# Attention over values: four column groups as two heads times two sets of query tiles

### Which function is being tuned?

```python
# x: (4, 1024, 256); 16 heads of width 16; all in float32
xn = _layernorm(x, axis=-1)
x = x + attention(xn, w_in, w_out) + local_layers(xn, ...)   # two layers of local attention and feed-forward

def attention(x, w_in, w_out):
    q, k, v = split_heads(x @ w_in.T)
    scores = einsum('bhqd,bhkd->bhqk', q / sqrt(D), k)
    scores = where(causal, scores, -inf)
    attn = softmax(scores, axis=-1)
    out = einsum('bhqk,bhkd->bhqd', attn, v)
    return join_heads(out) @ w_out.T
```

### What does the change do?

The four column groups of `ps_o` now hold two heads times two sets of query tiles, (0, 3, 4, 7) and (1, 2, 5, 6), so that all 1024 queries of a pair have their place in the bank at once. There are no partial sums, and the bank is copied once to a pair. The values' matmuls follow tile by tile, two tiles (`LAG`) behind the scores, with up to 256 columns each; where the two query tiles of a set aren't next to one another, the moving operand is read with a stride. Turning the output is four transposes, and moves from after tile 5 to after tile 4. The order of the tiles in the second pass changes, and with it the order of the masks on GpSimd. The three banks of `ps_t` stay.

```diff
-SECOND_PASS = (((0, 0),), ((1, 0), (3, 0)), ((2, 0), (6, 1)), ((0, 1),), ((1, 1),), ((2, 1),), ((3, 1),), ((4, 1),), ((5, 1), (7, 1)))
+SECOND_PASS = (((0, 0),), ((0, 1),), ((1, 0), (3, 0)), ((1, 1),), ((2, 0), (6, 1)), ((2, 1),), ((3, 1),), ((4, 1),), ((5, 1), (7, 1)))
-MASKED = [0, 1, 2, 7, 8]
+MASKED = [0, 2, 4, 7, 8]
+COLUMN_TILES = ((0, 3, 4, 7), (1, 2, 5, 6))
+LAG = 2
...
+def columns_of(kt, a, c):
+    tiles = [t for t in COLUMN_TILES[c] if on_diagonal(t, a) and t >= kt]
+    return tiles, 2 * a + (tiles[0] != COLUMN_TILES[c][2 * a]) if tiles else 0
...
-    return {"tile": (2 * n + (0, 2, 3)[n // 3], 2 * n + 1 + (0, 2, 3)[n // 3]), "maxima": (6,), "output": (14,)}[kind]
+    shift = 0 if n < 3 else 2 if n < 5 else 3
+    return {"tile": (2 * n + shift, 2 * n + 1 + shift), "maxima": (6,), "output": (12,)}[kind]
...
             def turn_output(i, j):
-                pe.wait_ge(sums_ready, 2 * number(i, j) + 2)
-                for t in range(KT):
-                    rows = slice(0, 2 * VW if t == 0 else P)
-                    mm = pe.matmul(ps_t[:, bank_of("output"), t * 2 * VW:(t + 1) * 2 * VW],
-                                   sums[j % 2][rows, t // CT, t % CT * P:(t % CT + 1) * P], fold[rows, :], start=True, stop=True)
+                pe.wait_ge(sums_ready, number(i, j) + 1)
+                for c in range(CT):
+                    mm = pe.transpose(ps_t[:, bank_of("output"), c * P:(c + 1) * P], sums[j % 2][:, c * P:(c + 1) * P], ident[:])
                 mm.then_inc(out_turned, 1)
...
-            def weighted(i, j, group):
+            def weighted(i, j, n):
                 u = number(i, j)
-                if group == "near":
+                if n == 0:
                     pe.wait_ge(v_ready, u + 1)
                     if not is_zero(u):
-                        pe.wait_ge(sums_ready, 2 * u)
-                if group == "far":
-                    pe.wait_ge(sums_ready, 2 * u + 1)
...
-                for part, partial, lo, cols in WEIGHTED[group]:
-                    n, start, at = PLACE[part]
-                    first = at + part[1] * CHUNK + lo - start
-                    for h in range(2):
-                        g = 2 * partial + h
-                        mm = pe.matmul(ps_o[g * VW:(g + 1) * VW, lo:lo + cols], vs[j][:, h, part[0], :],
-                                       buffer_of(j, n)[:, h, first:first + cols], start=part in STARTS, stop=part in STOPS)
...
+                for (kt, a), lo, cols, at in SECOND_PASS[n]:
+                    for c in range(2):
+                        tiles, place = columns_of(kt, a, c)
+                        if not tiles:
+                            continue
+                        first, step_ = at + tiles[0] * P - lo, (tiles[-1] - tiles[0]) * P
+                        for h in range(2):
+                            g = 2 * c + h
+                            held = buffer_of(j, n)[:, h, first:first + step_ + P]
+                            if step_ > P:
+                                held = held.rearrange("p (t n) -> p t n", n=P)[:, ::step_ // P, :]
+                            mm = pe.matmul(ps_o[g * VW:(g + 1) * VW, place * P:(place + len(tiles)) * P], vs[j][:, h, kt, :],
+                                           held, start=(kt, a) == (0, 0), stop=(kt, a) == ((7, 1), (5, 1))[c])
+                mm.then_inc(pv_done, 1)
...
             def step(i, j):                                    # TensorE
-                    if n == 1 and not is_start(i, j):
-                        weighted(*shifted(i, j, -1), "end")
+                    if n >= LAG:
+                        weighted(i, j, n - LAG)
+                    elif not is_start(i, j):
+                        weighted(*shifted(i, j, -1), TILES2 + n - LAG)
...
-                    if n == 3:
-                        weighted(i, j, "near")
-                    if n == 4:
-                        weighted(i, j, "near_end")
-                    if n == 5 and not is_start(i, j):
+                    if n == 4 and not is_start(i, j):
                         free_banks(i, j, "output")
                         turn_output(*shifted(i, j, -1))
-                    if n == 6:
-                        weighted(i, j, "far")
-                    if n == 8:
-                        weighted(i, j, "middle")
...
             def step(i, j):                                    # ScalarE
-                    if n == 1 and not is_start(i, j):
-                        keep_sums(*shifted(i, j, -1), 1)
-                    if n == 4:
-                        keep_sums(i, j, 0)
+                    if n == LAG - 1 and not is_start(i, j):
+                        keep_sums(*shifted(i, j, -1))
...
-                    if n == 5 and not is_start(i, j):
+                    if n == 4 and not is_start(i, j):
                         keep_turned(*shifted(i, j, -1))
```

More of the change, by code:

```diff
@@ L489, in attend @@
     max_parts = [tensor(ctx, f"max_parts{j}", [2 * KT, 2, P], F32R) for j in range(RING)]
-    sums = [tensor(ctx, f"sums{j}", [P, 2, CHUNK]) for j in range(2)]
-    fold = tensor(ctx, "fold", [P, 2 * VW])
+    sums = [tensor(ctx, f"sums{j}", [P, CHUNK]) for j in range(2)]
     turned = [tensor(ctx, f"turned{j}", [P, KT, 2, VW]) for j in range(2)]
@@ L516, in attend @@
     pv_done = sem("a_pv_done")
-    pv_half = sem("a_pv_half")
     sums_ready = sem("a_sums_ready")
@@ L524, in attend @@
     LOADS = 8 * 16
-    CONSTANTS = 2 * RING + 5
+    CONSTANTS = 2 * RING + 3
     def is_last(i, j, n=1):
@@ L576, in step @@
             def step(i, j):
-                for n in (0, 1, 2):
-                    mask_diagonal(i, j, n)
+                mask_diagonal(i, j, 0)
+                mask_diagonal(i, j, 2)
                 if not is_last(i, j):
                     maxima_lo(*shifted(i, j, 1))
+                mask_diagonal(i, j, 4)
                 if not is_last(i, j, 2):
@@ L584, in step @@
                     values_of(*shifted(i, j, 2))
+                mask_diagonal(i, j, 7)
                 if not is_start(i, j):
                     output(*shifted(i, j, -1))
-                for n in (7, 8):
-                    mask_diagonal(i, j, n)
+                mask_diagonal(i, j, 8)
             for j in range(2):
@@ L629, in store_tile @@
                 sp.wait_ge(out_done, HEADS2 * (b + 1))
-                sp.dma_start(attn_out[bass.ds(KT * b + n, 1)].rearrange("c p e -> p c e"),
+                sp.dma_start(attn_out[bass.ds(KT * b + COLUMN_TILES[n % 2][n // 2], 1)].rearrange("c p e -> p c e"),
                              heads_out[:, bass.ds(KT * b + n, 1), :]).then_inc(attn_stored, 16)
@@ L713, in scores_t @@
                 mm.then_inc(st_made, 1)
-            def weighted(i, j, group):
+            def weighted(i, j, n):
                 u = number(i, j)
-                if group == "near":
+                if n == 0:
                     pe.wait_ge(v_ready, u + 1)
                     if not is_zero(u):
-                        pe.wait_ge(sums_ready, 2 * u)
-                if group == "far":
-                    pe.wait_ge(sums_ready, 2 * u + 1)
-                last = TILES_OF[group][-1]
-                if last in MASKED:
-                    pe.wait_ge(masked, len(MASKED) * u + MASKED.index(last) + 1)
-                else:
-                    pe.wait_ge(p_ready, 2 * (TILES2 * u + last + 1))
-                for part, partial, lo, cols in WEIGHTED[group]:
-                    n, start, at = PLACE[part]
-                    first = at + part[1] * CHUNK + lo - start
-                    for h in range(2):
-                        g = 2 * partial + h
-                        mm = pe.matmul(ps_o[g * VW:(g + 1) * VW, lo:lo + cols], vs[j][:, h, part[0], :],
-                                       buffer_of(j, n)[:, h, first:first + cols], start=part in STARTS, stop=part in STOPS)
[L736 to L739, removed]
@@ new lines, in weighted @@
+                        pe.wait_ge(sums_ready, u)
+                if n in MASKED:
+                    pe.wait_ge(masked, len(MASKED) * u + MASKED.index(n) + 1)
+                else:
+                    pe.wait_ge(p_ready, 2 * (TILES2 * u + n + 1))
+                for (kt, a), lo, cols, at in SECOND_PASS[n]:
[11 more added lines that the diff above has]
+                                           held, start=(kt, a) == (0, 0), stop=(kt, a) == ((7, 1), (5, 1))[c])
@@ L780, in _ @@
                 step(TURNS - 1, j)
-            weighted(TURNS - 1, RING - 1, "end")
+            for n in range(LAG):
+                weighted(TURNS - 1, RING - 1, TILES2 + n - LAG)
             pe.wait_ge(p_ready, 2 * TILES2 * TWOS)
@@ L794, in exp_tile, with keep_sums @@
                     act.activation(buffer_of(j, n)[:, h], ps_t[:, bank_of("tile", n, h)], ACT.Exp).then_inc(p_ready, 1)
-            def keep_sums(i, j, a):
+            def keep_sums(i, j):
                 u = number(i, j)
[L798 to L804, removed]
+                act.wait_ge(pv_done, TILES2 * (u + 1))
```

(12 more changed lines are left out.)

### What did one profiled run look like?

How to read it: one execution, slowest core, us unless ns; L and a number is a source line. 1 busy time by engine, 2 the same in 40 slices (tenths; PEclk the granted TensorE clock), 3 DMA queues, 4 the chain that set the end, 5 groups by cost and what they waited for, 6 DMA issues and landing times. The chain is left out here.

```text
span 2169.4 us, 43763 instructions
## 1 busy us (share of the span) xinstructions
PE 1871.8 (86%) x13504; PEld 1380.9 (64%) x13504; DVE 1485.2 (68%) x4571; ACT 1211.5 (56%) x2781; POOL 880.4 (41%) x915
## 2 busy tenths in 40 slices
PE   6728888888886799999996999789999999699976
PEld 5613444444443577777774888667777777488865
DVE  5537888888870788888885444378888888544423
ACT  3305777777773577777774333357776777433321
POOL 1002232323231455555552444355555555144433
PEclk9856999999995899999998999989999999899988
DMA  5652122223211211101103121120111110122127
GB/s 180 227 136 72 47 64 53 70 53 70 53 42 48 70 31 31 31 28 31 31 26 98 42 72 53 33 62 30 31 31 30 31 31 23 59 59 59 49 78 252
DMA packets 129387, 136.30 MB, mean 63 GB/s; under 512 B 13844, under 2 KB 112936, under 8 KB 129080
## 3 DMA queue, kind: packets, MB, share of 16 engines
q1 hardware_dynamic: 129208, 134.11, 21.4%
HBM read 87.32 MB, written 46.68 MB: 62 GB/s over the span
## 5 line engine op out<-in xcount | busy, mean ns | idle before, releaser
L794 ACT ACTIVATE prob<-ps_t 128x512 f32<-128x512 f32 x576 | 313.0, 598 | 116.5 <-PE ps_t L711 112.1
L1063 POOL TENSOR_TENSOR plain<-plain,l_minus_half 128x8 f32<-128x8 f32 x128 | 211.0, 1648 | 376.8 <-DVE plain L1585 376.8
L1456 ACT ACTIVATE plain<-plain 128x256 f32<-128x256 f32 x512 | 255.4, 500 | 84.7 <-DVE plain L1614 84.5
L873 DVE CUSTOM_DVE_ANT_0 ps_s<-ps_s,causal 128x512 f32<-128x512 f32 (+3 forms) x512 | 236.4, 519 | 68.2 <-PE ps_s L670 68.2
L367 PE MATMUL l_ps_k<-wqkv_s,rounded 128*128 128x512 f32 x768 | 215.1, 416 | 16.7 <-DVE rounded L1574 13.2
L711 PE MATMUL ps_t<-qs,ks 50*128 50x512 f32 (+3 forms) x768 | 150.7, 430 | 71.4 <-ACT prob L794 36.2
L879 DVE TENSOR_REDUCE minus_far<-ps_s 128x1 f32<-128x512 f32 x256 | 164.2, 683 | 32.7 <-PE ps_s L670 31.5
L367 PEld LDWEIGHTS l_ps_k<-wqkv_s,rounded 128*128 128x128 f32 x768 | 137.1, 192 | 74.4 <-DVE rounded L1574 32.3
L670 PE MATMUL ps_s<-ks,qs 48*128 48x512 f32 (+3 forms) x768 | 131.2, 380 | 44.8 <-DMA ks<-k_parts 36.6
L711 PEld LDWEIGHTS ps_t<-qs,ks 50*128 50x128 f32 x768 | 67.2, 192 | 160.2 <-ACT prob L794 99.7
L734 PE MATMUL ps_o<-prob,vs 128*32 128x128 f32 (+2 forms) x1792 | 166.4, 471 | 1.1 <-POOL prob L560 1.1
(11 more groups left out here) (146 smaller groups left out, 3801.1 us busy)
## 6 DMA issues: line engine op xcount, KB each, us to landing
q_parts<-qk SPq DMA_DIRECT2D x32, 256.0 KB
k_parts<-qk SPq DMA_DIRECT2D x32, 256.0 KB
qs<-q_parts SPq DMA_DIRECT2D x64, 128.0 KB, 2.8
ks<-k_parts SPq DMA_DIRECT2D x64, 128.0 KB, 3.0
plain<-layer_in SPq DMA_DIRECT2D x128, 64.0 KB, 1.9
plain<-layer_in SPq DMA_DIRECT2D x64, 128.0 KB, 2.1
layer_mid<-plain SPq DMA_DIRECT2D x64, 128.0 KB, 1.7
plain<-layer_mid SPq DMA_DIRECT2D x32, 256.0 KB, 5.1
```

Source lines behind the costliest of these rows:

```text
L794: act.activation(buffer_of(j, n)[:, h], ps_t[:, bank_of("tile", n, h)], ACT.Exp).then_inc(p_ready, 1)
L873: ins = dve.tensor_tensor_reduce(made, made, causal[:, CHUNK - n:CHUNK], -1.0, -NEG, ALU.add, ALU.min, minus_max[half][:, h, t:t + 1])
L1063: pool.tensor_tensor(side(rnorm, s), side(norm2, s), side(minus_half, s), ALU.pow).then_inc(r_ready, 1)
L1456: ins = act.activation(prob[p][:, h2, :], prob[p][:, h2, :], ACT.Exp, bias=minus_max[:, h:h + 1], scale=-1.0, accum_out=row_sum[:, h:h + 1])
```

### What were the times without the change?

| | |
|---|---|
| median of 3 runs | 2165.52 us (2163.54 to 2174.56) |
| the profiled execution's own time | 2171.15 us |
| its span in the profile | 2169.4 us |
| TensorE, busy share of the span | 86% |
| VectorE | 68% |
| ScalarE | 56% |
| GpSimd | 41% |
| stretch 230 to 640 us, inside the attention stage | TensorE 350.63, VectorE 334.47, ScalarE 302.31, GpSimd 115.42 us busy of 410.00, granted clock 1.00 |

### Faster or slower?

Run time went down by 3.3%.

The changed kernel takes 2093.61 us in the median (2090.53 to 2103.3, 4 runs) against 2164.53 us for the kernel before in the same comparison: 70.9 us less, a ratio of 0.9674 (95% interval 0.9635 to 0.9712). The forecast was 2132 us, within 2104 to 2164 us. The direction was right; the gain is over twice the 33 us forecast.

What follows compares the result with a forecast made beforehand. VectorE and ScalarE were taken to wait for TensorE's in-order queue. A shorter, evener queue would save 1.1 us a pair, 33 us over 30 pairs, giving 2132 us, between 2104 and 2164 us.

Steps and rivals of the forecast that it cites:

- What bounds the stage: Attention stage, steady part: no engine is full at 15.39 us a pair; VectorE and ScalarE wait for TensorE's in-order queue.
- The change in TensorE's work: TensorE's queue, per pair: 1.5 us less from turning the output, up to 0.8 us more from places; net about 0.7 less.
- What this is worth: VectorE's waiting for scores falls from 2.8 to about 1.7 us; a pair takes 14.3 us, 1.1 less.
- Spreading the values' matmuls: Values' matmuls on TensorE: 44 replace 28, in nine places instead of five, costing up to 0.8 us a pair.
- The short turn: Turning the output on TensorE: four transposes, about 0.55 us, replace eight matmuls, 2.12 us; 1.5 us leave the queue.
- The copy that left ScalarE: ScalarE, per pair: one of two copies of the sums goes, taking off 0.60 us.
- The last pairs: End of the attention stage: only 30 pairs in the full pattern were counted, 33 us, with nothing later taking it back.
- The feared delay: Values matmuls before the next scores delay exponentials 0.2 us at nine tiles, 1.8 us a pair: 2187 us; slower 0.12.

### Why was the prediction right in direction and too small?

- **What bounds the stage: right.** The prediction said that no engine was full and that VectorE (busy 12.6 of 15.4 us a pair) and ScalarE both wait for TensorE's in-order queue. After the change VectorE is 95% busy in the steady stretch (440 to 575 us), and its waits for score matmuls fell from 61.6 to 4.6 us between 300 and 800 us. The page "TensorE: Matmul & The Clock Gate" of the Trainium skill (section "The mechanism") says that matmuls start and end strictly in program order; the trace agrees: the next score tile started at 511.53 us, behind a bunch of 1.07 us that had begun at 510.52.
- **The change in TensorE's work: right.** Forecast 0.7 us less a pair, as 1.5 us less for turning the output and up to 0.8 us more for more places; measured 0.67 us less (13.16 to 12.49 us busy).
- **What this is worth: the step that failed.** The prediction let VectorE's waiting fall from 2.8 to 1.7 us a pair, little more than the net work that leaves TensorE's queue, and had no term for the evenness of what stays. VectorE's idle time fell to about 0.6 us (6.16 of 135 us), and a pair from 15.48 to 13.25 us. Most of the gain isn't the work saved (0.67 us) but TensorE's own idle time, which fell from 2.32 to 0.76 us a pair: after a bunch of 1.07 us of values' matmuls ScalarE waited 0.59 to 0.71 us for the next scores, after one tile's group of 0.64 us only 0.16 to 0.28 us. Those groups fit into the time in which TensorE would otherwise wait for the exponentials.
- **Spreading the values' matmuls: a cost to TensorE, as booked, but a gain for the pair.** The prediction booked four more places as up to 0.8 us of TensorE's time and nothing on the other side. With the five bunches put back alone in the changed kernel, same matmuls, TensorE was busy 11.82 us a pair instead of 12.49, yet a pair took 14.36 us and the kernel 2129.68 us: spreading is worth 1.11 us a pair when the turn is short.
- **The short turn: right in size, but not alone.** Forecast 1.5 us out of the queue, measured 2.12 to 0.66 us. (The 0.83 us that ScalarE's copy waits for the long turn lie inside the 2.12 us and are not another 0.83, as the prediction reads them: the turn runs from 513.37 us, the copy starts at 515.53.) In the kernel before, with only the turn made short, a pair went from 15.48 to 14.81 us (2140.92 us), and VectorE still waited 2.1 us a pair for scores; in the changed kernel, the long turn alone put a pair back to 14.62 us (2133.13 us).
- **The copy that left ScalarE: too large.** 0.60 us a pair off ScalarE's work was counted; with one more such copy in the changed kernel a pair grew by 0.18 us, from 13.25 to 13.43, and the kernel took 2102.03 us.
- **The last pairs: left out.** The prediction counted 30 equal pairs and nothing behind them. The last three intervals between pairs fell from 47.9 to 30.2 us in the profiled executions, 17.8 of the 80.6 us between their spans. TensorE's granted clock fell there to about half of full speed before (0.65 and 0.58 over the two stretches of 20 us) and stayed at 1.00 after. With unread score tiles added there, the kernel before kept 1.00 and its last three intervals took 37.2 us, so about 11 us were the clock there; the median of ten runs fell by 6.6 us. The Trainium skill's page "TensorE: Matmul & The Clock Gate" (section "What's actually happening") says that the clock follows how busy TensorE has been; this run agrees, 1.00 with the added work against 0.65 and 0.58 without.
- **The feared delay didn't come.** The prediction's way to a slower kernel was that nine groups of values' matmuls, one ahead of each tile's scores, would each delay the exponentials by 0.2 us more. ScalarE's wait for transposed scores fell instead, from 2.97 to 1.67 us a pair in the steady stretch.

The main cause: the blocks that hold up the score tiles in TensorE's in-order queue became short. The longest block of matmuls between two score tiles fell from the 2.05 us of the turn to 1.16 us (one tile's values and the turn, 508.50 to 509.66 us), and the bunches of 1.07 us and more gave way to groups of 0.64. It took both the short turn and the spreading: in the changed kernel, undoing the turn cost 1.37 us a pair and undoing the spreading 1.11. With both and the second copy undone a pair took 15.75 us and the kernel 2188.18 us, so the rest of the change, taken together, brought no time. Spreading alone in the kernel before was not run, and why the long turn costs more in the even queue than in the bunched one (1.37 against 0.67 us a pair) stays open.

### What carries over to other kernels?

Where two engines feed on one in-order queue, size a change by the longest block that stands between two pieces of work they wait for, not by the sum of the work: here 0.67 us less work on TensorE gave 2.23 us a pair. Cut side work into pieces that fit the wait for the next input. A single step can look small while another long block stands: the short turn alone brought 0.67 us a pair, and with the rest of the change in place it was worth 1.37. Look at the ends of a pipelined loop too: where a pass runs out, an engine has less to do and its clock can fall, as TensorE's did here from 1.00 to 0.50.

### What was not expected of the hardware?

TensorE's granted clock fell from 1.00 to 0.50 in the last pairs of the kernel before, although its longest wait just ahead of the fall was 1.37 us. From 644 to 648 us, just before, it was busy 2.38 of 4 us. In the changed kernel it was busy 2.90 of 4 us at the like place (581 to 585 us), with no wait above 0.52 us, and kept 1.00. Adding matmuls that nobody reads made those pairs about 11 us shorter. At the start of the stage the clock rose at different times in different executions; in the profiled one with the long turn put back it was still 0.50 at 300 us, and pairs took 24.4 us there. What sets that time was not looked into.
